# Moving a weight cast to GpSimd and reordering the first layernorm on VectorE in a fused mixer and expert kernel

### What does this kernel compute?

```
x = layernorm(x + mixer(x))     # in-projection, width-3 conv, silu, softplus steps, decayed cumsum, gate, out-projection
x = layernorm(x + experts(x))   # softmax over 8 experts, top 2, plus one shared expert
h = silu(xt @ W1 + B1) * (xt @ W3 + B3);  y += c[:, None] * (h @ W2 + B2)
```

### Which lines change?

The cast of the high part of weight group 1 counted from 0, the second of three, moves from ScalarE to GpSimd, behind `split_w13_first`. With it gone, ScalarE's `copy_centered(1)` follows the table load. On VectorE, `norm_x1(0)` stands between the statistics of chunks 2 and 3, and `high_x1_first` stands ahead of `norm_x1(2)`. The last centred block of w2 and b2, which lie side by side now, are copied by one instruction.

```diff
-        w2_raw = sb("w2_raw", [P, NX, P])
+        w2_raw = sb("w2_raw", [P, NX + 1, P])
-        b2_raw = sb("b2_raw", [P, P])
+        b2_raw = w2_raw[:, NX]
...
-                        pe.wait_ge(last_copied, 3)
+                        pe.wait_ge(last_copied, 2)
...
-            def high_w13(g):
-                act.wait_ge(w13_loaded[g], 16)
-                act.activation(group(w13_h, g), group(w13_raw, g), ACT.Copy).then_inc(w13_high, 1)
...
             act.preload_act_table_set("abs_reciprocal_sqrt_and_small")
-            high_w13(1)
             copy_centered(1)
...
-                dve.tensor_copy(w2_raw[:, NX - 1], ps_last[:, 0:P]).then_inc(last_copied, 1)
-                dve.tensor_copy(b2_raw[:], ps_last[:, P:2 * P]).then_inc(last_copied, 1)
+                dve.tensor_copy(w2_raw[:, NX - 1:], ps_last.rearrange("p (k d) -> p k d", d=P)).then_inc(last_copied, 1)
                 dve.tensor_copy(b2_hl[:], ps_last[:, P:2 * P]).then_inc(last_copied, 1)
...
             x1_stats(2)
+            norm_x1(0)
             x1_stats(3)
             x1_var(1)
-            norm_x1(0)
+            high_x1_first()
             norm_x1(2)
-            high_x1_first()
             scale_scores(0)
...
+            def high_w13(g):
+                pool.wait_ge(w13_loaded[g], 16)
+                pool.tensor_copy(group(w13_h, g), group(w13_raw, g)).then_inc(w13_high, 1)
...
             split_w13_first()
+            high_w13(1)
             weigh_c_front()
```

More of the change, by code:

```diff
@@ L1129, in split_w2 @@
                 else:
-                    pool.wait_ge(last_copied, 3)
+                    pool.wait_ge(last_copied, 2)
                 pool.tensor_copy(group(w2_h, g), group(w2_raw, g)).then_inc(w2_high, 1)
```

### What does the profiler show before the change?

The page is one execution under the profiler, slowest core; times in us unless marked ns, Lnnn a source line. Parts: engine busy times, 40 slices in busy tenths (PEclk is TensorE's granted clock), DMA queues, the critical chain, the costliest instruction groups (busy, mean ns, idle before and its releaser), DMA issues.

```text
span 52.1 us, 904 instructions; the slowest of 8 cores (50.8 to 52.1 us)
## 1 busy us (share of the span) xinstructions
PE 46.8 (90%) x286; PEld 37.5 (72%) x286; DVE 36.3 (70%) x89; ACT 35.6 (68%) x60; POOL 29.9 (57%) x49
## 2 busy tenths in 40 slices
PE   4998979999999998979789999999999999999700
PEld 4995627242539996868679988886888999999600
DVE  0000089999257979996798899859598999966800
ACT  4500376899858999996759695935998599492510
POOL 5988976595004088699950029996999039500000
PEclk9999999999999999999999999999999999999999
DMA  0599989997100000000000000000399700000042
GB/s 0 136 284 225 183 225 317 245 322 269 64 0 0 0 13 0 0 0 6 0 0 6 0 0 0 0 13 14 74 209 206 300 20 0 0 0 0 0 119 83
DMA packets 2581, 4.34 MB, mean 83 GB/s; under 512 B 264, under 2 KB 1288, under 8 KB 2576
## 3 DMA queue, kind: packets, MB, share of 16 engines
q1 hardware_dynamic: 2576, 4.28, 30.5%
HBM read 4.00 MB, written 0.28 MB: 82 GB/s over the span
## 4 chain that ended last, share of the span: by engine, by line
PE 66%; ACT 9%; DVE 8%; DMA 8%; issue 2%; POOL 1%; DVEq 0%; ACTq 0%
DMA lead<-lead_dram 8%; PE psD L301 6%; PE psX L270 4%; PE psX L262 4%; PE psX L260 4%; PE psX L261 4%; PE psZ L260 4%; PE psZ L262 3%; PE psZ L261 3%; PE psD L260 3%; PE psD L262 3%; PE psD L261 3%; PE psZ L270 3%; PE psD L306 3%; ACT L693 2%
## 5 line engine op out<-in xcount | busy, mean ns | idle before, releaser
L742 DVE SCALAR_TENSOR_TENSOR conv<-psX,lead,conv 128x256 f32<-128x256 f32 (+1 forms) x6 | 3.3, 572 | 6.8 <-ACT conv L563 6.7
L267 PE MATMUL psD<-const-float32-0.0 128*128 128x128 f32 x24 | 5.0, 377 | 0.8 <-PEq L1231 0.8
L267 PEld LDWEIGHTS psD<-const-float32-0.0 128*128 128x128 f32 x24 | 4.5, 284 | 0.7 <-issue 0.7
L563 ACT ACTIVATE conv<-psX,lead 128x256 f32<-128x256 f32 (+1 forms) x3 | 1.8, 628 | 4.0 <-PE psX L270 4.0
L1157 POOL TENSOR_TENSOR h_l<-conv,h_h 128x512 fp32r<-128x512 f32 x3 | 3.9, 1311 | 0.4 <-ACT h_h L677 0.4
L1157 POOL TENSOR_TENSOR h_l<-term,h_h 128x512 fp32r<-128x512 f32 x2 | 2.6, 1316 | 2.0 <-ACT h_h L677 2.0
L1146 POOL TENSOR_TENSOR w_l<-w_raw,w_h 128x768 fp32r<-128x768 f32 x2 | 3.6, 1810 | 0.0
L270 PE MATMUL psX<-lead 128*128 128x258 f32 x8 | 2.7, 471 | 0.6 <-DVE conv L742 0.4
L1133 POOL TENSOR_TENSOR w_l<-w_raw,w_h 128x384 fp32r<-128x384 f32 x3 | 3.1, 1021 | 0.2
L301 PE MATMUL psD<-xconv,wdt_sb 128*128 128x512 f32 x6 | 3.1, 627 | 0.0
L677 ACT ACTIVATE h_h<-conv 128x512 fp32r<-128x512 f32 x3 | 1.9, 629 | 1.5 <-DVE conv L950 1.5
(11 more groups left out here) (245 smaller groups left out, 165.4 us busy)
## 6 DMA issues: line engine op xcount, KB each, us to landing
w_raw<-w_dram SPq DMA_DIRECT2D x3, 384.0 KB, 9.0
w_turned<-w_dram SPq DMA_DIRECT2D x1, 576.0 KB, 8.8
ae<-weights_dram SPq DMA_DIRECT2D x2, 256.0 KB, 5.3
xconv<-weights_dram SPq DMA_DIRECT2D x2, 256.0 KB, 6.2
lead<-lead_dram SPq DMA_DIRECT2D x1, 352.0 KB, 4.0
lead<-lead_dram SPq DMA_DIRECT2D x1, 289.0 KB, 4.1
out_dram<-o_tm SPq DMA_DIRECT2D x2, 128.0 KB, 2.0
wdt_sb<-w_dt_dram SPq DMA_DIRECT2D x1, 224.0 KB, 5.7
```

The lines of the kernel that those rows point to most:

```text
L267: pe.matmul(dst[:, 0:P], nothing, nothing, start=True, stop=True)
L742: dve.scalar_tensor_tensor(out=to, in0=ps, scalar=const(u, w), in1=to, op0=ALU.mult, op1=ALU.add).then_inc(convolved, 1)
```

### How fast was the old version?

| | before |
|---|---|
| median of 3 runs (lowest to highest) | 53.63 us (53.49 to 53.75) |
| the profiled execution's own time | 53.89 us |
| its span on the slowest core (all cores) | 52.1 us (50.8 to 52.1) |
| TensorE busy | 46.8 us, 90% |
| VectorE, ScalarE, GpSimd busy | 36.3, 35.6, 29.9 us |
| granted TensorE clock, mean of the cores | 0.98 to 1.0 |
| VectorE's copies at lines 861, 862, 863 | start 17.95, 18.15, 18.35, 0.28 us each |
| VectorE's wait before line 776, right after them | 0.19 us, for ScalarE (line 592) |
| ScalarE's cast at line 602 | 22.22, 0.84 us |

### What was expected?

From the first expert matmul TensorE runs nearly without a gap, so the start of line 444, behind the first layernorm's chain of waits, sets the time: 53.63 + 0.17 = 53.8 us, range 53.45 to 54.1 us.

### What happened to the run time?

The edit hardly moved the run time (+0.38%).

The changed kernel takes 53.84 us against 53.64 us, medians of 22 runs each; the ratio is 1.0038, 95% interval [1.0021, 1.0055]: 0.2 us slower. All ratios here leave out the executions in which the cores of a die showed a lower granted clock and took longer.

A forecast was written before the change was run, and what follows sets the result against it.

The forecast's parts named there:

- The parts said to be worth nothing: Before the experts: GpSimd's cast fits a 3.15 us gap, ScalarE's 0.84 us sooner copy meets a wait, VectorE saves some 0.2 us; no gain.
- Norm 0 and the first transposes earlier by 0.33 us: First layernorm: norm 0 starts at about 24.78 instead of 25.11 us, the first transposes at about 25.24 instead of 25.57.
- The second pair of transposes 0.46 us later: First layernorm: norm 2, behind the cast of the first half, runs 26.05 to 26.37 us; the pair starts at about 26.51.
- 0.25 us from the second pair to line 444: TensorE before the experts: the pair takes 0.25 us, so line 444 starts at about 26.76 instead of 26.59 us, 0.17 later.
- Routing 0.45 us later: Routing on VectorE moves some 0.45 us later; its slack was expected to take most of that, with nothing in the sum.
- The strongest way to a gain: Mixer's last part: relieved engines bring the second transposes forward, line 444 starts 0.2 us sooner, time 53.4 us; faster, chance 0.12.

### Why the prediction came out right, and where it did not

The forecast was 53.8 us and the measurement 53.84 us. Moments below are us from the start of TensorE's first projection of y_a, the mixer's last stage, and are medians of the cores. The main cause of the 0.2 us is the new order on VectorE: norm 0 between the statistics of chunks 2 and 3, and the cast of the first half (chunks 0 and 1) ahead of norm 2. With the order of before put back and all else of the change kept, every moment from the mixer's end to the first product of layer 2 agreed with the kernel before within 0.01 us; with the new order, that product started 0.24 us later (18.59 against 18.35). The direction was forecast by an argument that holds in part; that the sum met the number was luck, since two of its terms missed in opposite directions and one step had the right number on half of its reason.

**The parts said to be worth nothing** (GpSimd's cast in a gap, ScalarE's earlier copy ahead of a wait, one copy fewer) were worth nothing: the run with the old order kept them all and changed no moment by more than 0.01 us. ScalarE's wait before its square grew from 0.39 to 1.12 us. The cast on GpSimd was not without effect. Where it ran beside one of VectorE's products, that product took up to 1.31 us instead of 0.70, and waits further on took up the difference: all cores needed 13.73 to 13.74 us from the projection of z to the first projection of y_a, before and after.

**Norm 0 and the first transposes earlier by 0.33 us**: right. Norm 0 started at 2.24 instead of 2.62, the transposes at 2.73 instead of 3.08.

**The second pair of transposes 0.46 us later, because norm 2 stands behind the cast of the first half**: the size was right (4.01 against 3.57), and in the changed kernel norm 2 does start where the cast lets VectorE go, at 3.53. The step that failed is the one that makes this cast the reason: without it in front, the pair would have been nearly as late. The prediction took the second inverse deviation as ready at its old moment. But norm 0, put between the statistics of chunks 2 and 3, pushes the variance of chunk 3 and with it that inverse deviation from 2.74 to 3.11 us, to end at 3.40. With norm 0 moved alone, and the cast still behind norm 2, norm 2 started at 3.44 and the second pair at 3.94: 0.37 of the 0.44 us. The cast ahead of norm 2 adds the other 0.07. Both delays end at nearly the same moment (3.44 and 3.53), and the prediction saw only the one that ends last.

The two moves can't be priced apart and added. Norm 0 moved alone cost 0.17 us up to the first expert product and as much up to the first product of layer 2. The cast moved alone cost 0.42 and 0.61 us, since VectorE then waits for transposes that are not early. Together they cost 0.08 and 0.24: the early norm 0 pulls the cast forward into the time in which VectorE would wait for the second inverse deviation anyway, and the early cast takes away what holds the first expert product when norm 0 is moved alone (there the cast starts at 3.71 and the product at 4.27, 0.14 us after the cast's end; in the kernel before it was 0.15).

**0.25 us from the second pair to line 444, the first expert product**: too much. It was read from the first pair and the matmul on zeros behind it; the expert product followed the second pair by 0.16 us (26.09 to 26.25 in the timeline of after). This term of the sum was mis-sized: the first expert product started 0.08 us later and not 0.17.

**Routing 0.45 us later, and "I expect its slack to take most of that"**: the delay was right (8.66 against 8.21), and only 0.16 us of it reached layer 2. Those went through VectorE's gate 0, ScalarE's silu of expert 3, its copy of the routing weights, its silu of expert 4, VectorE's gate 4 and weighing, and TensorE's spread of weights. This term stood in the sum as nothing. With the low part of the second half put behind the maxima of routing, the last step of routing started at 8.42 and the first product of layer 2 was 0.06 instead of 0.24 us late.

What counts is how late routing is against TensorE, not against before. It was 0.21 us late against TensorE with norm 0 moved alone (0.38 - 0.17), and that cost nothing; 0.37 late in the changed kernel (0.45 - 0.08), for 0.16; and 0.38 late with the cast moved alone (0.80 - 0.42), for 0.19. All three fit a slack of about 0.2 us, and the trace of before shows it: gate 0 ended at 31.55 us (30.80 + 0.75), and the silu of expert 3, which also needs it, was released by TensorE and started at 31.80, 0.25 us later. In the changed kernel, where gate 0 releases it, it starts 0.09 us behind gate 0's end (31.60 to 31.69), so that 0.16 of the 0.25 us were free; the few hundredths missing to 0.2 were taken up between that silu and layer 2.

So the trace moved by 0.08 + 0.16 = 0.24 us and the time by 0.2, where 0.17 + 0 had been forecast. One core of the changed kernel lost another 0.37 us in layer 2, where VectorE waited 0.28 us for a DMA of routing weights; whether routing's lateness caused that stays open. The strongest way to a gain, second transposes that come forward too, did not happen: they came 0.44 us later. The 53.4 us named for it also lay just outside the range that was given, 53.45 to 54.1 us.

### What carries over to other kernels?

When an instruction is moved ahead on an engine, ask first what it displaces. Here 0.35 us of work, put in front of a statistic, delayed a hand-over to another engine and back, and that delay met TensorE where the early result did not help: TensorE, which runs its program in order, stood idle for 0.64 us before the second pair of transposes, with the input of the expert product behind them ready. Read slack against the engine that would be delayed, and for each condition of a wait, not by its releaser alone: an instruction of ScalarE that waits 0.6 us for TensorE can have another condition that was met only 0.25 us before. And a loss beside a noisy time is best measured on a common zero inside the trace: here the eight cores agreed within 0.02 us up to the first expert product and within 0.05 us up to the second layer, before and after, while the intervals of the ratios were 0.3 to 1% wide.

The Trainium skill, page "Perfetto Trace Analysis", section "Optimization Strategy", advises finding the gaps on the busiest engine and what updates the semaphore behind each. By the traces here that rule finds the gap before the second pair of transposes (0.64 us, released by norm 2), and it has to be followed on: one step further back lies VectorE's own order.

### What did the runs show of the hardware that was not expected?

VectorE's product `skip_a` (128 x 512, both inputs in SBUF) takes 0.74 us by itself and up to 2.29 us where GpSimd subtracts 128 x 768 in SBUF, in the kernel before as in the changed one. Two places of the timeline of after, first core 6, where they do not overlap:

```profile
10.66 1.81 POOL L1117 TENSOR_TENSOR w_l<-w_raw,w_h 128x768 fp32r<-128x768 f32 x1
12.68 0.74 DVE L809 SCALAR_TENSOR_TENSOR skip_a<-xconv,lead,sz_a 128x512 f32<-128x512 f32 x1
```

and core 4, where they do:

```profile
11.90 1.85 POOL L1117 TENSOR_TENSOR w_l<-w_raw,w_h 128x768 fp32r<-128x768 f32 x1
12.01 2.29 DVE L809 SCALAR_TENSOR_TENSOR skip_a<-xconv,lead,sz_a 128x512 f32<-128x512 f32 x1
```

VectorE's product ends 0.55 us behind GpSimd's subtraction (14.30 against 13.75). The subtraction took 1.81 us here by itself and 1.85 us beside the product; on other cores, where it began beside another of VectorE's products, it took up to 2.03 us. The cast that this change moves to GpSimd meets VectorE in the same way, core 4 of after:

```profile
14.07 0.92 POOL L1132 CAST w_h<-w_raw 128x768 fp32r<-128x768 f32 x1 [0.31 <-DMA w_raw<-w_dram]
14.23 1.31 DVE L758 TENSOR_TENSOR psD<-dt,xconv 128x512 f32<-128x512 f32 x1
```

Without overlap, as on core 6, that product takes 0.70 us and the cast 0.83 us. It cost nothing here, since all cores reached the first projection of y_a 13.73 to 13.74 us after that of z. The Trainium skill, page "Advanced Engine Details and Errata", section "GPSIMD Details", says that the Pool engine "shares a read and a write interface with DVE" and that this conflicts with VectorE's instructions that have two SBUF inputs. This case's trace agrees: 2.29 us against 0.74 us.
